# Softmax denominators: normalized chunk by chunk inside attention, or gathered as columns and applied in one pass before the output projection

### Which function is being tuned?

```python
# layer 0: attention a (causal), ffn (an attention block with two experts), attention b (retention scan), ffn again
x = x + _L0_attn_a_ref(_layernorm(x), ...)   # causal softmax attention, 16 heads of 64
x = x + _L0_ffn_ref(_layernorm(x), ...)      # full softmax attention with gated low-rank terms
x = x + _L0_attn_b_ref(_layernorm(x), ...)
x = x + _L0_ffn_ref(_layernorm(x), ...)
...
# inside attention a (the ffn block has the same form, no mask, scale inside q)
scores = jnp.einsum('bhtc,bhkc->bhtk', q, k) * scale
scores = jnp.where(causal, scores, -jnp.inf)
attn = jax.nn.softmax(scores, axis=-1)
out = jnp.einsum('bhtk,bhkc->bhtc', attn, v)
out = out.transpose(0, 2, 1, 3).reshape(B, S, d_k)
return jnp.einsum('bsv,dv->bsd', out, o_proj_weight)
```

### Which lines change?

Inside attention, Ln, Exp, the rank-1 matmuls and the multiplies go. In their place `emit_colify` turns the two denominator rows of a chunk into columns of a PSUM bank, with 8 float32 matmuls of 128 x 1, after the first key tile of the next chunk. The causal stage issues a query or key group every 2 key tiles. Before the output projection one VectorE reciprocal covers all 256 columns; it is split into two bfloat16 parts, and for each of 64 (head, chunk) blocks 8 bfloat16 matmuls spread it over 64 partitions and VectorE multiplies. The first matmuls that read the result wait for the whole of this pass.

```diff
-        cad = 3 if causal else 4
+        cad = 2 if causal else 4
 
         @blk.tensor
         def _(t):
-            def emit_rank1(cc, h01):
-                half = cc % 2
-                if h01 == 0:
-                    t.wait_ge(snd.sem, B["snd"] + cc + 1)
-                else:
-                    t.wait_ge(vnm.sem, B["vnm"] + 2 * cc + 1)
-                tnb.inc(t.matmul(
-                    PSB[6][0:64, :], bufs["ONESROW"][0:1, 0:64],
-                    DENS[0:1, half * 2 * CH + h01 * CH:
-                         half * 2 * CH + (h01 + 1) * CH],
-                    start=True, stop=True))
+            def emit_colify(p, c):
+                t.wait_ge(vce.sem, B["vce"] + p * NC + c + 1)
+                half = (p * NC + c) % 2
+                last = None
+                for h01 in range(2):
+                    h = 2 * p + h01
+                    for sub in range(4):
+                        col = (h * NC + c) * 4 + sub
+                        last = t.matmul(
+                            DEN[:, col:col + 1],
+                            DENS[0:1, half * 2 * CH + h01 * CH + sub * 128:
+                                 half * 2 * CH + h01 * CH + (sub + 1) * 128],
+                            bufs["IDENT"][0:1, 0:1], start=True, stop=True)
+                td.inc(last)
...
             TS_MAP = {0: 0, 1: 1, 2: 2, 3: 3, 4: 4, 5: 5, 6: 6, 7: 7,
-                      8: 8, 11: 9, 13: 10}
+                      8: 8, 10: 9, 12: 10}
...
-                        if tk == 1 and norm_pend:
-                            emit_rank1(norm_pend[0], 0)
-                        if tk == 3 and norm_pend:
-                            emit_rank1(norm_pend.pop(0), 1)
+                        if tk == 0 and col_pend:
+                            emit_colify(*col_pend.pop(0))
...
+            while col_pend:
+                emit_colify(*col_pend.pop(0))
...
-            def den_recip(cc, step):
-                half = cc % 2
-                dh = DENS[0:1, half * 2 * CH:half * 2 * CH + 2 * CH]
-                if step == 0:
-                    s.wait_ge(vce.sem, B["vce"] + cc + 1)
-                    P.smark(s.activation(dh, dh, AF.Ln))
-                else:
-                    P.sjoin(s)
-                    snd.inc(s.activation(dh, dh, AF.Exp, scale=-1.0))
...
-                        if tk == 0 and sden_pend:
-                            den_recip(sden_pend[0], 0)
-                            den_recip(sden_pend.pop(0), 1)
...
-                      8: 8, 9: 9, 10: 10, 11: 11, 14: 12}
-            vnorm_pend = []
+                      8: 8, 9: 9, 10: 10, 11: 11, 13: 12}
...
-                def norm_mult(h01):
-                    ccn = vnorm_pend[0]
-                    pn, cn_ = ccn // NC, ccn % NC
-                    h = 2 * pn + h01
-                    v.wait_ge(tnb.sem, B["tnb"] + 2 * ccn + 1 + h01)
-                    sl = ACT2[h // 2][(h % 2) * 64:(h % 2) * 64 + 64,
-                                      cn_ * CH:(cn_ + 1) * CH]
-                    vnm.inc(v.tensor_tensor(sl, sl, PSB[6][0:64, :], ALU.mult))
-                    if h01 == 1:
-                        vnorm_pend.pop(0)
...
-                        if tk == 2 and vnorm_pend:
-                            norm_mult(0)
-                        if tk == 3 and vnorm_pend:
-                            norm_mult(1)
...
-                        v.wait_ge(tnb.sem, B["tnb"] + 2 * (cc - 2) + 2)
+                        v.wait_ge(td.sem, B["td"] + cc - 1)
...
+        tn, vn = P.c("t_nb"), P.c("v_nm")
+        tn0, vn0 = tn.v, vn.v
+
+        if do_cn:
+            @blk.vector
+            def _(v):
+                P.vmark(v.reciprocal(bufs["RECIP"][:], PSB[6][:, 0:256]))
+                P.vjoin(v)
+                P.vmark(v.tensor_copy(bufs["RECIPH"][:], bufs["RECIP"][:]))
+                P.vjoin(v)
+                vn.inc(v.tensor_sub(bufs["RECIPL"][:], bufs["RECIP"][:],
+                                    bufs["RECIPH"][:]))
+
+            @blk.tensor
+            def _(t):
+                t.wait_ge(vn.sem, vn0 + 1)
+                i = 0
+                for h in range(NH):
+                    for c in range(NC):
+                        bank = i % 2
+                        if i >= 2:
+                            t.wait_ge(vn.sem, vn0 + 1 + i - 1)
+                        last = None
+                        for sub in range(4):
+                            col = (h * NC + c) * 4 + sub
+                            for rp in (bufs["RECIPH"], bufs["RECIPL"]):
+                                last = t.matmul(
+                                    PSB[bank][0:64, sub * 128:(sub + 1) * 128],
+                                    rp[:, col:col + 1].broadcast_to([128, 64]),
+                                    bufs["IDENTB"][:],
+                                    start=(rp is bufs["RECIPH"]),
+                                    stop=(rp is bufs["RECIPL"]))
+                        tn.inc(last)
+                        i += 1
+
+            @blk.vector
+            def _(v):
+                i = 0
+                for h in range(NH):
+                    for c in range(NC):
+                        v.wait_ge(tn.sem, tn0 + i + 1)
+                        bank = i % 2
+                        sl = ACT2[h // 2][(h % 2) * 64:(h % 2) * 64 + 64,
+                                          c * CH:(c + 1) * CH]
+                        vn.inc(v.tensor_tensor(sl, sl, PSB[bank][0:64, :],
+                                               ALU.mult))
+                        i += 1
+        ncn = vn.v - vn0
...
         if ffn:
             @blk.tensor
             def _(t):
+                t.wait_ge(vn.sem, vn0 + ncn)
...
             t.wait_ge(gq.sem, gq0 + 16)
+            t.wait_ge(vn.sem, vn0 + ncn)
```

More of the change, by code:

```diff
@@ L537, in emit_attention @@
     ts, ex, vm, pv = P.c("t_s"), P.c("s_ex"), P.c("v_m"), P.c("t_pv")
-    vce, snd = P.c("v_ce"), P.c("s_nd")
-    tnb, vnm = P.c("t_nb2"), P.c("v_nm2")
+    vce, td = P.c("v_ce"), P.c("t_d")
     B = dict(tqk=tqk.v, vev=vev.v, snc=snc.v, ts=ts.v, ex=ex.v,
-             vm=vm.v, pv=pv.v, vce=vce.v, snd=snd.v, tnb=tnb.v, vnm=vnm.v)
+             vm=vm.v, pv=pv.v, vce=vce.v, td=td.v)
     aq0 = [aq[0].v, aq[1].v]
@@ L624, in t_qk_group @@
             qk_state["free"] = B["vev"] + 13 * p + consumed
-        cad = 3 if causal else 4
+        cad = 2 if causal else 4
         @blk.tensor
         def _(t):
-            def emit_rank1(cc, h01):
-                half = cc % 2
-                if h01 == 0:
-                    t.wait_ge(snd.sem, B["snd"] + cc + 1)
-                else:
-                    t.wait_ge(vnm.sem, B["vnm"] + 2 * cc + 1)
-                tnb.inc(t.matmul(
-                    PSB[6][0:64, :], bufs["ONESROW"][0:1, 0:64],
-                    DENS[0:1, half * 2 * CH + h01 * CH:
-                         half * 2 * CH + (h01 + 1) * CH],
-                    start=True, stop=True))
+            def emit_colify(p, c):
[12 more added lines that the diff above has]
+                td.inc(last)
             for g in range(11):
                 t_qk_group(t, 0, g)
-            norm_pend = []
+            col_pend = []
             TS_MAP = {0: 0, 1: 1, 2: 2, 3: 3, 4: 4, 5: 5, 6: 6, 7: 7,
-                      8: 8, 11: 9, 13: 10}
+                      8: 8, 10: 9, 12: 10}
             for p in range(NP):
@@ L701, in _ @@
                             t_qk_group(t, p + 1, qkq.pop(0))
[L702 to L706, removed]
+                    col_pend.append((p, c))
+            while col_pend:
+                emit_colify(*col_pend.pop(0))
         @blk.scalar
@@ L722, in negc_math @@
                               -softmax_scale))
-            def den_recip(cc, step):
-                half = cc % 2
-                dh = DENS[0:1, half * 2 * CH:half * 2 * CH + 2 * CH]
-                if step == 0:
-                    s.wait_ge(vce.sem, B["vce"] + cc + 1)
-                    P.smark(s.activation(dh, dh, AF.Ln))
-                else:
-                    P.sjoin(s)
-                    snd.inc(s.activation(dh, dh, AF.Exp, scale=-1.0))
-            sden_pend = []
             negc_math(0)
@@ L758, in _ @@
                             si[0] += 1
-                    sden_pend.append(p * NC + c)
                 if not done_negc[0]:
                     negc_math(p + 1)
[L762 to L765, removed]
         ev_state = {}
@@ L876, in _ @@
                                       c * CH:(c + 1) * CH], PSB[5][0:64, :]))
-                    vnorm_pend.append(cc)
                     if c == NC - 1:
@@ L880, in _ @@
                             v_evgroup(v, p + 1, evq.pop(0))
-            while vnorm_pend:
-                norm_mult(0)
-                norm_mult(1)
 def emit_ctxnorm(P, bufs, tag):
```

### What does the profiler show before the change?

One profiled execution on the slowest core, in us unless ns is written; L12 is line 12 of the kernel. 1 busy time (PEld: TensorE's weight loads), 2 busy tenths in 40 slices (PEclk: granted clock), 3 DMA queues, 4 the chain that ended last, 5 costly groups with the idle time before them and its releaser, 6 DMA issues. The chain is left out here.

```text
span 4519.0 us, 35677 instructions; the slowest of 8 cores (4467.3 to 4519.0 us)
## 1 busy us (share of the span) xinstructions
PE 3200.5 (71%) x11127; PEld 986.7 (22%) x11127; DVE 1434.7 (32%) x1998; ACT 1707.3 (38%) x1680; POOL 65.2 (1%) x81
## 2 busy tenths in 40 slices
PE   3677777776547878888787646456287878878778
PEld 1221212212122222222221212122132222222213
DVE  5333333332562121221211555534632122222212
ACT  0035554552000656565665000020003666565561
POOL 0000000000000000000000000000000000000000
PEclk6767777877668877787777867678588778777778
DMA  2200000004321000000001611017111000000005
GB/s 85 28 5 5 5 10 5 1 1 112 130 38 19 10 1 5 5 5 5 1 1 38 205 19 19 0 36 224 28 19 14 5 5 5 5 5 1 1 1 168
DMA packets 91195, 144.07 MB, mean 32 GB/s; under 512 B 62057, under 2 KB 70394, under 8 KB 78604
## 3 DMA queue, kind: packets, MB, share of 16 engines
q1 hardware_dynamic: 18108, 104.04, 7.1%
q0 software_dynamic: 72912, 37.75, 6.3%
HBM read 145.97 MB, written 33.55 MB: 40 GB/s over the span
## 5 line engine op out<-in xcount | busy, mean ns | idle before, releaser
L748 ACT ACTIVATE ringf<-psd,negcb 128x1024 bf16<-128x1024 f32 x1024 | 1081.3, 1121 | 661.3 <-PE psd L681 659.8
L748 ACT ACTIVATE ringa<-psd,negcb 128x1024 bf16<-128x1024 f32 x320 | 344.3, 1116 | 344.1 <-PE psd L681 314.9
L661 PE MATMUL psb<-ringf,vprf 128*65 128x512 bf16 x1024 | 463.0, 452 | 10.5 <-ACT ringf L748 9.1
L636 PE MATMUL psb<-densf,c_ONESROW 1*64 1x512 f32 x256 | 244.9, 1057 | 308.6 <-ACT densf L732 306.7
L678 PE MATMUL psd<-qpairf,kpairf 64*128 64x512 bf16 x1024 | 434.5, 434 | 21.8 <-ACT ringf L748 2.9
L665 PE MATMUL psb<-ringf,vprf 128*65 128x512 bf16 x1024 | 441.2, 431 | 0.0
L681 PE MATMUL psd<-qpairf,kpairf 64*128 64x512 bf16 x1024 | 440.6, 440 | 0.0
L833 DVE TENSOR_TENSOR act<-act,psb 64x512 bf16<-64x512 bf16 x192 | 130.6, 680 | 751.8 <-PE psb L636 597.7
L678 PEld LDWEIGHTS psd<-qpairf,kpairf 64*128 64x128 bf16 x1024 | 92.0, 95 | 601.1 <-issue 600.8
L636 PE MATMUL psb<-densa,c_ONESROW 1*64 1x512 f32 x128 | 102.3, 892 | 159.5 <-ACT densa L732 158.3
L715 ACT ACT_TABLE_LOAD x3 | 3.8, 1283 | 510.5 <-DVE grow L809 510.5
(11 more groups left out here) (247 smaller groups left out, 3636.6 us busy)
## 6 DMA issues: line engine op xcount, KB each, us to landing
lnstf<-Xs SPq DMA_DIRECT2D x16, 1024.0 KB, 5.1
xof<-Xs SPq DMA_DIRECT2D x16, 1024.0 KB, 6.6
lnsta<-xT SPq DMA_DIRECT2D x8, 1024.0 KB, 5.8
xoa<-xT SPq DMA_DIRECT2D x8, 1024.0 KB, 6.5
Xs<-xna SPq DMA_DIRECT2D x8, 1024.0 KB, 8.5
Xs<-xnf SPq DMA_DIRECT2D x8, 1024.0 KB, 8.6
lnstb<-Xs SPq DMA_DIRECT2D x8, 1024.0 KB, 5.2
xob<-Xs SPq DMA_DIRECT2D x8, 1024.0 KB, 6.8
```

The costliest lines, as they stand in the source:

```text
L636: tnb.inc(t.matmul(PSB[6][0:64, :], bufs["ONESROW"][0:1, 0:64], DENS[0:1, half * 2 * CH + h01 * CH: half * 2 * CH + (h01 + 1) * CH], start ...
L661: t.matmul(PSB[4][0:65, :], VP[tkpv][:, hA * 65:hA * 65 + 65], RING[slot][:, 0:512], start=(tkpv == 0), stop=(tkpv == n - 1))
L748: ex.inc(s.activation(RING[slot][:], pd[:], AF.Exp, bias=NEGC[:, p:p + 1], scale=softmax_scale))
```

### What were the times without the change?

| what | value |
|---|---|
| median of 2 runs | 4492.86 us (4490.05 to 4495.67) |
| the profiled execution | 4520.59 us |
| its span on the slowest core | 4519.0 us |
| spans of the 8 cores | 4467.3 to 4519.0 us |
| granted TensorE clock, mean of a core | 0.757 to 0.776 of full speed |
| TensorE busy | 3200.5 us, 71% |
| ScalarE busy | 1707.3 us, 38% |
| VectorE busy | 1434.7 us, 32% |

### Did it help?

The edit saved 4.6% of the run time.

The kernel after takes 0.954 of the time before, with a 95% interval of 0.9498 to 0.9582. From 4493 us that is 4286 us; five of its six executions that count lie between 4281 and 4301 us, the sixth at 4331 us. The forecast was 4370 us in a range of 4275 to 4480 us: the right direction, and 84 us too little gain. In some executions all cores of a die run at a lower clock; ratios and times here leave them out, while the medians over everything, 4508.55 and 4330.7 us, contain them.

The account below looks back on a forecast made before the run. TensorE was taken to bound all three attention stages. Savings of 300 us at boundaries and 35 us more, less 250 us for the pass, plus 40 us hidden, gave 125 us less: 4370 us, range 4275 to 4480 us.

Parts of the forecast that it names:

- the wait from 4.9 us to about 2.5 us a chunk: At each of 96 chunk boundaries, TensorE would wait only for VectorE's copies, about 2.5 us instead of about 4.9 us.
- Transposes at 2.9 us a chunk: At each chunk boundary, 8 float32 matmuls of two passes, 16 passes at 184 ns, would take 2.9 us.
- Attention as a whole: 335 us forecast: Inside the three attention stages: 300 us less at 96 boundaries and stage-end drains, plus an estimated 35 us more.
- shorter stretches at the low clock and earlier query and key groups: In attention, less low-clock time behind the wait and earlier query and key groups would together save 35 us.
- I estimate 1.3 us a round, since the clock will be low there: Between attention and output projection, 192 normalization rounds at 1.3 us would add 250 us, about 40 us of it hidden.
- The strongest way to slower: Small matmuls cost 0.27 us each: passes 410 us, transposes 4.3 us a chunk, kernel near 4590 us; over 2% slower: 0.09.

### Why was the prediction right, and where its terms were off?

**The main cause is that Ln and Exp left the chain at each chunk boundary.** Before, TensorE's first broadcast matmul of a chunk waited for VectorE's copies and then for Ln and Exp on ScalarE; after, its transposes wait for the copies alone. The prediction took the wait from 4.9 us to about 2.5 us a chunk by reading which link ended it last. That was right: the wait fell from 468 us over 96 chunks to 258 us, 2.7 us a chunk. Leaving Ln and Exp out of the kernel before, and nothing else, brought 4159 and 4171 us, 0.927 of the time before; putting them back into the kernel after brought 4582 us in place of 4284. So this link is worth about 300 to 330 us, more than the net gain of 207 us.

**Transposes at 2.9 us a chunk.** Their busy time was 2.8 us, against 3.6 us for the two broadcast matmuls that they replace. That it came so close is in part luck. The 2.9 us were 16 times a weight load of 184 ns, but the 16 records took 1.91 us at a boundary where the granted clock was 1.00 and 3.5 us at one where it was 0.50, and 2.8 us is the mean of such boundaries. The exchange itself brings little: the kernel before without Ln and Exp takes 4165 us, the kernel after without the pass and without the loss from the moved slots 4180 - 61 = 4119 us, so about 45 us by difference, of which some 12 us are the denser causal cadence. That sum was argued, not run.

**Attention as a whole: 335 us forecast, 308 us measured on one core of each run.** Of the forecast, 300 us were the wait and the matmuls at the boundaries. They fell by 210 us and 80 us, 290 in all. The rest, named "shorter stretches at the low clock and earlier query and key groups", was put at 35 us and came to about 18 us, and its parts hide two errors. The clock gave more: in the full stages the granted clock rose from 0.78 to 0.87, and with Ln and Exp alone left out the kernel became 328 us faster for 228 us of wait removed. The groups gave less than nothing: with their slots put back and all else as after, the kernel takes 4219 and 4227 us, so the change's new slots cost 61 us, while the denser cadence of the causal stage brings about 12 us. The step that failed is the gain "from the earlier query and key groups": I counted an earlier issue as a gain without asking whether the inputs are there by then. TensorE waited 40.8 us for ScalarE's row math where it had waited 10.1 us.

**The pass: "I estimate 1.3 us a round, since the clock will be low there".** This is the term that was mis-sized and made the forecast 84 us too high. A round takes 0.77 us, 148 us for all 192 instead of 250: in the last pass the clock was low for the first 3 us of matmuls and full for the remaining 49 us. VectorE, with a multiply of 0.64 to 0.68 us in each round, is then the busiest engine. Net, the pass costs 105 us (4284 against 4180 us without it) where the prediction had 250 - 40 = 210 us. The two errors together, +105 us from the pass and about -25 us in attention, make up the 84 us. The whole then reads: 328 us won by the link, about 45 us by the exchange of the matmuls and the cadence, 105 us lost to the pass and 61 us to the slots, 207 us net. It adds up by its making, since the 45 us are what the other terms leave.

The Trainium skill ("TensorE: Matmul & The Clock Gate", section "HAM oscillation — how this bites in real kernels") says that waits between bursts of matmuls put TensorE back to its lower clock each time, so that the next burst starts at half speed. This case's trace agrees in the main: at one boundary of each kernel the granted clock reads 0.50 during 8.4 us (before) and about 6 us (after) of full-width work behind the wait. At another boundary of the kernel after the clock held at 1.00 through 1.91 us of transposes behind the wait and fell only then.

The same page, section "Back-to-back issue gap", gives about 56 ns for isolated matmuls of 128 columns at the full clock and about 81 ns where each comes with a weight load. In the pass the traces show 0.06 us from one to the next although each has its own load, of 64 columns, so the first figure is the nearer one here.

**The strongest way to slower** supposed 0.27 us for each small matmul because loads would not overlap. It did not occur: they followed each other every 0.06 us at the full clock. Its sum was also off. With 410 us for the pass and 2.5 + 4.3 us for a boundary, the prediction's own terms give about 4665 us, not 4590.

### What carries over to other kernels?

Read at each stage boundary which link ends the bottleneck engine's wait last: taking about 2 us of another engine's work out of that link was worth more here than all the work that was moved, and what came on top of the shorter wait, with a higher granted clock, was a third to a half of it. Work that is moved out of the overlapped loop into a phase of its own should be priced at the pace of its slowest engine and at the clock that this phase itself gets; here the clock of the stage around it gave a price twice too high. Look also at where the moved work waits: leaving out the pass and then the transposes too took the kernel from 4180 to 3704 us, far more than the 267.5 us that the transposes were busy. And when a schedule table is shifted by a slot, check for each entry that its input is ready in the new slot: two entries moved by one slot, with the copy behind them, cost 61 us in 4284.

### What did the runs show of the hardware that was not expected?

- The clock came back quickly in dense small work: in the last pass, matmuls of 128 columns that kept TensorE 77% busy (37.80 of 49.30 us) ran at a granted clock of 1.00, after about 3 us at 0.50.
- The same wait of 2.68 us did not have the same effect everywhere. At one boundary the clock fell during it, 3.48 us of 1-column float32 transposes ran at 0.50, and the full-width work behind them did so for about another 6 us. At the next boundary the transposes ran at 1.00 and took 1.91 us, and the 3.6 us behind them averaged 0.53.
- Shorter stops did not prevent the lower level either. Without the pass and the transposes TensorE stood still for 1.20 us and 0.80 us at the boundary shown, and 1.1 us behind the second stop the clock was still at 0.51 for 3.5 us; the stage as a whole averaged 0.92.

```profile
1611.10:1614.60 3.50, 3.50 (x10) 0.63 (x8) 0.72 (x2) 1.56 (x2) 0.00 (x0) 0.51 0.02 5
```
